# Experts' weights with neighbouring channels on one partition, later reciprocals, 64-row scatters

**Profiler page.** How to read it: one execution, slowest core, us unless ns; L and a number is a source line. 1 busy time by engine, 2 the same in 40 slices (tenths; PEclk the granted TensorE clock), 3 DMA queues, 4 the chain that set the end, 5 groups by cost and what they waited for, 6 DMA issues and landing times. The chain is left out here.

```text
span 2619.6 us, 35391 instructions
## 1 busy us (share of the span) xinstructions
PE 2321.5 (89%) x13533; PEld 1184.2 (45%) x13533; DVE 1427.1 (54%) x1694; ACT 1342.4 (51%) x1720; POOL 355.7 (14%) x309
## 2 busy tenths in 40 slices
PE   5999968999999999999999999969969998888890
PEld 3888833333333333333333333334456554454450
DVE  3434206787757788577784868838974111111122
ACT  2333236788877888778787888803311121111110
POOL 0000001100111000110001100043200222222220
PEclk7999978999999999999999999979989999999995
DMA  5444486201562005720056300077633999999987
GB/s 193 177 176 168 156 186 125 46 5 27 108 134 48 10 5 110 148 55 9 5 109 133 70 7 8 1 239 244 200 109 123 343 349 310 307 334 320 307 240 272
DMA packets 232069, 387.58 MB, mean 148 GB/s; under 512 B 26416, under 2 KB 109392, under 8 KB 231952
## 3 DMA queue, kind: packets, MB, share of 16 engines
q1 hardware_dynamic: 206544, 316.65, 40.7%
q0 software_dynamic: 21184, 60.93, 8.7%
q10 hardware_dynamic: 4224, 8.39, 0.8%
HBM read 291.75 MB, written 93.86 MB: 147 GB/s over the span
## 5 line engine op out<-in xcount | busy, mean ns | idle before, releaser
L649 ACT ACTIVATE at_w<-s_ps 128x1024 f32<-128x1024 f32 (+3 forms) x1152 | 1042.1, 954 | 302.2 <-PE s_ps L719 267.2
L677 DVE TENSOR_TENSOR at_acc<-at_acc,at_w 128x2048 f32<-128x2048 f32 x368 | 846.5, 2300 | 37.1 <-DVE at_acc L677 1.4
L719 PE MATMUL s_ps<-at_q_stack,at_k_stack 128*128 128x512 f32 (+3 forms) x2304 | 654.3, 406 | 21.4 <-DMA at_vals<-v_scratch 21.4
L719 PEld LDWEIGHTS s_ps<-at_q_stack,at_k_stack 128*128 128x128 f32 x2304 | 380.5, 189 | 509.1 <-ACT at_w L649 383.7
L735 PE MATMUL num_ps<-at_w,at_vals 128*32 128x512 f32 (+3 forms) x4608 | 576.5, 572 | 36.0 <-POOL at_w L700 21.4
L700 POOL TENSOR_SCALAR_AFFINE_SELECT at_w<-at_w 128x512 f32<-128x512 f32 x128 | 140.9, 1105 | 1338.1 <-ACT at_w L649 1337.6
L735 PEld LDWEIGHTS num_ps<-at_w,at_vals 128*32 128x32 f32 x4608 | 96.2, 108 | 250.2 <-issue 177.8
L686 DVE TENSOR_SCALAR at_dens<-den_ps 128x512 f32<-128x512 f32 x32 | 22.1, 692 | 274.7 <-PE den_ps L739 274.7
L1388 POOL DMA_INDIRECT acc_scratch<-e_y,e_to_rows x64 | 100.4, 1568 | 409.5 <-issue 222.8
L1453 DVE COPY e_to_rows<-add_at 128x1 uint32 x32 | 4.9, 154 | 247.4 <-POOLq L1395 247.2
L1052 PE MATMUL d_y_ps<-d_woT,d_oT 128*128 128x512 f32 x256 | 116.0, 608 | 10.8 <-POOL d_oT L878 10.8
(11 more groups left out here) (198 smaller groups left out, 2328.4 us busy)
## 6 DMA issues: line engine op xcount, KB each, us to landing
at_k_stack<-k_scratch SPq DMA_DIRECT2D x128, 256.0 KB, 5.2
at_q_stack<-q_scratch SPq DMA_DIRECT2D x128, 256.0 KB, 8.2
first_wg<-in_L_ffn_w_gate_dram SPq DMA_DIRECT2D x16, 1536.0 KB, 8.9
first_wu<-in_L_ffn_w_up_dram SPq DMA_DIRECT2D x16, 1536.0 KB, 12.7
first_wd<-in_L_ffn_w_down_dram SPq DMA_DIRECT2D x16, 1536.0 KB, 11.8
e_wg<-in_L_ffn_w_gate_dram SPq DMA_DIRECT2D x16, 1536.0 KB, 9.5
e_wu<-in_L_ffn_w_up_dram SPq DMA_DIRECT2D x16, 1536.0 KB, 13.4
e_wd<-in_L_ffn_w_down_dram SPq DMA_DIRECT2D x16, 1536.0 KB, 11.9
```

Source lines behind the costliest of these rows:

```text
L649: nc.scalar.activation(w[:, step % 4, 2 * half:2 * half + 2, q0:], s_ps[:, pair_banks(step, half), q0:], ACT.Relu, bias=SHIFT).then_inc(re ...
L677: nc.vector.tensor_tensor(total, prev, w[:, step % 4, :, :], ALU.add).then_inc(added, 1)
L719: last = nc.tensor.matmul(s_ps[:, banks.start + n, q0:], kst[:, h, j * P:(j + 1) * P], qst[:, i % 4, h, q0:], start=True, stop=True)
```

**Old kernel.**

- median of 3 runs: 2621.09 us (2616.62 to 2621.74)
- the profiled execution's own time: 2621.37 us
- its span: 2619.6 us
- TensorE busy: 2321.5 us, 89%
- VectorE, ScalarE, GpSimd busy: 1427.1, 1342.4, 355.7 us
- mean granted TensorE clock: 0.952
- 700 to 1100 us (attention): TensorE busy 376.8 of 400 us, DMA share 0.35
- 2000 to 2200 us (experts): TensorE busy 183.1 of 200 us, DMA share 0.99
- 2200 to 2400 us (experts): TensorE busy 181.6 of 200 us, DMA share 0.97

**Reference program.**

```python
w = jnp.where(causal, jax.nn.relu(scores - ATTN_THRESHOLD), 0.0)
w = w / (jnp.sum(w, axis=-1, keepdims=True) + EPS)
out = jnp.einsum('bhqk,bhkd->bhqd', w, v)
...
x_ec = xf[tok_ec]                                     # (64 experts, 64 slots, 512)
g = jax.nn.silu(jnp.einsum('ech,ehi->eci', x_ec, w_gate))   # w_gate, w_up (64, 512, 384)
u = jnp.einsum('ech,ehi->eci', x_ec, w_up)
y = jnp.einsum('eci,eih->ech', g * u, w_down)         # w_down (64, 384, 512)
contrib = (y * w_ec[..., None]).reshape(-1, h)
combined = jnp.zeros_like(xf).at[tok_ec.reshape(-1)].add(contrib)
sg = jax.nn.silu(xf @ w_sh_gate)
su = xf @ w_sh_up
combined = combined + sg * su @ w_sh_down
```

**Patch.** Every weight matrix of the experts and of the shared gate and up products is laid into SBUF so that a partition holds neighbouring rows of the matrix, `(p k)` in place of `(k p)`: one run of 6144 bytes per expert and partition instead of four of 1536 (three of 2048 for the down weights). The transposes that make the matching operands read every fourth (third) element of a row. The denominators of attention go to DRAM when a tile ends, come back spread over 128 partitions four steps later, and the reciprocal is taken nine steps after the tile's end instead of three. A scatter passes only the 64 rows of its own expert, and the slot lists need no mask for the other 64.

```diff
+def every(row, step, first):
+    return row.rearrange("p (n s) -> p n s", s=step)[:, :, first]
...
-        evacuated += [None, None, ("r", g, i, 0)]
+        evacuated += [(now + 4, ("c", g, i, 0)), (now + 9, ("r", g, i, 0))]
...
                 elif kind == "n":
                     sp.wait_ge(den_out, m + 1)
-                    if m >= 2:
-                        sp.wait_ge(rden_ready, m - 1)
                     for h in range(HG):
-                        sp.dma_start(few[b][h * CUT:(h + 1) * CUT, :], dens[h * HD:h * HD + 1, b, :]
-                            ).then_inc(few_in[b], 16)
+                        sp.dma_start(den_dram[m:m + 1, h * TT:(h + 1) * TT], dens[h * HD:h * HD + 1, b, :]
+                                     ).then_inc(dens_out[b], 16)
...
+                elif kind == "c":
+                    sp.wait_ge(dens_out[b], 16 * HG * (m // 2 + 1))
+                    if m >= 2:
+                        sp.wait_ge(rden_ready, m - 1)
+                    sp.dma_start(few[b][:, :], den_dram[m, :].rearrange("(p f) -> p f", p=P)).then_inc(few_in[b], 16)
...
-                        last = nc.tensor.transpose(misc[:, k, t * P:(t + 1) * P], xn[b][:, t, k * P:(k + 1) * P],
+                        last = nc.tensor.transpose(misc[:, k, t * P:(t + 1) * P], every(xn[b][:, t, :], KT, k),
...
     for w, src in ((wg, w_gate), (wu, w_up)):
-        sp.dma_start(w[:, :, :, :], src[bass.ds(n * 2, 2), :, :].rearrange("e (k p) i -> p e k i", p=P)
+        sp.dma_start(w[:, :, :, :], src[bass.ds(n * 2, 2), :, :].rearrange("e (p k) i -> p e k i", p=P)
...
-    sp.dma_start(wd[:, :, :, :], w_down[bass.ds(n * 2, 2), :, :].rearrange("e (f p) c -> p e f c", p=P)
+    sp.dma_start(wd[:, :, :, :], w_down[bass.ds(n * 2, 2), :, :].rearrange("e (p f) c -> p e f c", p=P)
...
+            done(nc.vector.tensor_tensor(tok[:, :], tok[:, :], spare[:, :], ALU.subtract))
+            done(nc.vector.scalar_tensor_tensor(tok[:, :], key[:, :], 0.0, tok[:, :], ALU.is_gt, ALU.mult))
+            done(nc.vector.tensor_tensor(tok[:, :], tok[:, :], spare[:, :], ALU.add))
             for b in range(2):
-                done(nc.vector.tensor_tensor(tok[:, :], tok[:, :], spare[:, :], ALU.subtract))
-                done(nc.vector.scalar_tensor_tensor(tok[:, :], key[:, :], 0.0, tok[:, :], ALU.is_gt, ALU.mult))
-                done(nc.vector.scalar_tensor_tensor(tok[:, :], tok[:, :], own[:, b:b + 1], spare[:, :],
-                                                    ALU.mult, ALU.add))
-                done(nc.vector.tensor_copy(add_at[:, b, 0:NE // 2], tok[:, :]))
-                done(nc.vector.tensor_scalar(tok[:, :], key[:, :], -1.0, float(T), ALU.mult, ALU.add))
+                done(nc.vector.tensor_copy(add_at[:, b, :], tok[b * CAP:(b + 1) * CAP, :]))
...
                         pool.indirect_dma_start(acc_dram, bass.IndirectOffsetOnAxis(
-                            ap=to_rows[b][:, one:1 + one], axis=0), y[b][:, :], None, bounds_check=T + P - 1,
+                            ap=to_rows[b][:, one:1 + one], axis=0), y[b][slots[one], :], None, bounds_check=T + P - 1,
...
-                    last = nc.tensor.transpose(x_ps[:, k, :], xg[b][:, k * P:(k + 1) * P], ident[:, :])
+                    last = nc.tensor.transpose(x_ps[:, k, :], every(xg[b][:, 0:C], KT, k), ident[:, :])
...
-                    last = nc.tensor.transpose(hT_ps[:, f * P:(f + 1) * P], hid[:, f * P:(f + 1) * P], ident[:, :])
+                    last = nc.tensor.transpose(hT_ps[:, f * P:(f + 1) * P], every(hid[:, :], FT, f), ident[:, :])
```

More of the change, by code:

```diff
@@ L375, in turn_columns @@
                 for k in range(KT):
-                    last = nc.tensor.transpose(turned[:, n % 2, k * P:(k + 1) * P],
-                                               rows[:, m, k * P:(k + 1) * P], ident[:, :])
+                    part = rows[:, m, k * P:(k + 1) * P] if m in (SA, CA) else every(rows[:, m, :], KT, k)
+                    last = nc.tensor.transpose(turned[:, n % 2, k * P:(k + 1) * P], part, ident[:, :])
                 last.then_inc(turned_ready, 1)
@@ L462, in attention_plan @@
 def attention_plan(NT):
-    plan, late, evacuated = [], [], []
+    plan, late, evacuated, now = [], [], [], 0
     for g in range(NG):
@@ L474, in attention_plan @@
                 if len(late) > 2:
-                    products(plan, evacuated, *late.pop(0))
+                    products(plan, evacuated, now, *late.pop(0))
                 plan.append(("t", g, i, j))
@@ L481, in attention_plan @@
                     plan.append(("l", g + 1, j // (2 * TB), 0))
[L482 to L485, removed]
+                evacuated.sort()
+                while evacuated and evacuated[0][0] <= now:
+                    plan.append(evacuated.pop(0)[1])
+                now += 1
                 lg, li, lj = late[0]
@@ L489, in attention_plan, with products @@
     for g, i, j in late:
-        products(plan, evacuated, g, i, j)
-    return plan + [e for e in evacuated if e]
+        products(plan, evacuated, now, g, i, j)
+    return plan + [e for _, e in sorted(evacuated)]
 def ends_chunk(i, j):
     return j < TB * i and ((j + 1) % CHUNK == 0 or j + 1 == TB * i)
-def products(plan, evacuated, g, i, j):
+def products(plan, evacuated, now, g, i, j):
     if j > 1 and ends_chunk(i, j - 2):
@@ L505, in products, with attention @@
         plan.append(("n", g, i, 0))
-        evacuated += [None, None, ("r", g, i, 0)]
-def attention(nc, k_dram, q_dram, v_dram, T, oT_dram, rden_dram, keep):
+        evacuated += [(now + 4, ("c", g, i, 0)), (now + 9, ("r", g, i, 0))]
+def attention(nc, k_dram, q_dram, v_dram, T, oT_dram, den_dram, rden_dram, keep):
     NT = T // TT
@@ L522, in attention @@
     PAIRS = 3
-    CUT = P // HG
     def step_of(g, i, j):
@@ L577, in attention @@
         o_out = [sem(f"o_out{b}") for b in range(2)]
+        dens_out = [sem(f"dens_out{b}") for b in range(2)]
         few_in = [sem(f"few_in{b}") for b in range(2)]
@@ L621, in _ @@
                     sp.wait_ge(den_out, m + 1)
+                    for h in range(HG):
+                        sp.dma_start(den_dram[m:m + 1, h * TT:(h + 1) * TT], dens[h * HD:h * HD + 1, b, :]
+                                     ).then_inc(dens_out[b], 16)
+                    sp.wait_ge(num_out, m + 1)
+                    sp.dma_start(oT_dram[g * P:(g + 1) * P, i * TT:(i + 1) * TT], o[:, b, :]).then_inc(o_out[b], 16)
+                elif kind == "c":
+                    sp.wait_ge(dens_out[b], 16 * HG * (m // 2 + 1))
                     if m >= 2:
                         sp.wait_ge(rden_ready, m - 1)
-                    for h in range(HG):
-                        sp.dma_start(few[b][h * CUT:(h + 1) * CUT, :], dens[h * HD:h * HD + 1, b, :]
-                            ).then_inc(few_in[b], 16)
-                    sp.wait_ge(num_out, m + 1)
-                    sp.dma_start(oT_dram[g * P:(g + 1) * P, i * TT:(i + 1) * TT], o[:, b, :]).then_inc(o_out[b], 16)
+                    sp.dma_start(few[b][:, :], den_dram[m, :].rearrange("(p f) -> p f", p=P)).then_inc(few_in[b], 16)
                 elif kind == "r":
@@ L683, in _ @@
                     if m >= 2:
-                        dve.wait_ge(few_in[b], 16 * HG * (m // 2))
+                        dve.wait_ge(dens_out[b], 16 * HG * (m // 2))
                     nc.vector.tensor_scalar(dens[:, b, :], den[:, :], ATT_EPS, None, ALU.add).then_inc(den_out, 1)
                 elif kind == "r":
-                    dve.wait_ge(few_in[b], 16 * HG * (m // 2 + 1))
+                    dve.wait_ge(few_in[b], 16 * (m // 2 + 1))
                     if m >= 2:
@@ L846, in _ @@
             sp.dma_start(w_shd[:, :, :], w_sh_down.rearrange("(f p) c -> p f c", p=P)).then_inc(down_in, 16)
-            sp.dma_start(shg[:, :, :], w_sh_gate.rearrange("(k p) i -> p k i", p=P)).then_inc(sh_in, 16)
-            sp.dma_start(shu[:, :, :], w_sh_up.rearrange("(k p) i -> p k i", p=P)).then_inc(sh_in, 16)
+            sp.dma_start(shg[:, :, :], w_sh_gate.rearrange("(p k) i -> p k i", p=P)).then_inc(sh_in, 16)
+            sp.dma_start(shu[:, :, :], w_sh_up.rearrange("(p k) i -> p k i", p=P)).then_inc(sh_in, 16)
             put_x1(0, 0)
@@ L1105, in _ @@
             for k in range(KT):
-                last = nc.tensor.transpose(misc[:, k, 0:NE], router_rows[:, k * P:(k + 1) * P], ident[0:NE, 0:NE])
+                last = nc.tensor.transpose(misc[:, k, 0:NE], every(router_rows[:, :], KT, k), ident[0:NE, 0:NE])
             last.then_inc(w_turned, 1)
@@ L1182, in slot_lists @@
         pairs = sb("pairs", [NE // 2, 2 * CAP])
-        key, tok, own = sb("key", [P, NE // 2]), sb("tok", [P, NE // 2]), sb("own", [P, 2])
+        key, tok = sb("key", [P, NE // 2]), sb("tok", [P, NE // 2])
         spare, sparei = sb("spare", [P, NE // 2]), sb("sparei", [P, NE // 2], mybir.dt.int32)
@@ L1199, in _ @@
             done = chained(pool, consts)
[L1200 to L1205, removed]
```

(9 more changed lines are left out.)

**Forecast.** It took serial scatters to bound the experts' stage and reciprocals awaiting small transfers to hold up attention. Terms: 2621 - 30 (experts) - 20 (reciprocals) + 2 (DRAM) - 3 (slot lists, last scatters) = 2570 us, between 2540 and 2602.

**After the run.** The kernel now needs 2.4% less time.

The changed kernel takes 2557.38 us (median of 3 runs, 2556.66 to 2558.05) against 2621.09 us: a ratio of 0.9762, 95% interval 0.9739 to 0.9784, so 64 us less. The mean granted TensorE clock rose from 0.952 to 0.962.

The account below looks back on a forecast made before the run.

Parts of the forecast that it names:

- That the chain of two serial scatters a pair sets the period of the experts' stage: Experts' stage: two scatters in succession, 7.6 us each from issue to landing, fill with their issues a pair's 17.4 us.
- That both the halved scatters and the long runs loosen that chain: Experts' stage: 64-row scatters land in 5 to 6 us, 6144-byte weight runs need a quarter of the descriptors; both loosen the chain.
- 30 us for the experts' stage, TensorE's wait and little more: Experts' stage: TensorE's own work becomes the bound, so its whole 33 us wait goes, less some clock loss: 30 us gained.
- A loss to the clock: Experts' stage: some loss to the clock, not sized separately, was deducted from TensorE's 33 us wait to give 30 us.
- 20 us for the late reciprocals: Attention: reciprocals nine steps later remove most of VectorE's 50.2 us wait; not all TensorE's 34.1 us depend on it: 20 us gained.
- 2 us for the way through DRAM at the end of attention: End of attention: one more transfer, where nothing hides it, costs 2 us.
- 1 us for the shorter slot lists: Slot lists: making them shorter saves about 1 us.
- 2 us for the last scatters: Last scatters: the change saves 2 us there.
- The strongest way to the slower side: Transposes: some 350 strided reads at 0.2 us more each cost TensorE 70 us, giving 2640 us; slower overall had chance 0.07.

**Why the prediction came out as it did.**

The forecast was 2570 us, between 2540 and 2602; measured were 2557.38. The main cause of the 64 us: two kinds of small transfers stood in the path of engines that take their work in order, and the change made one kind shorter (the scatters) and the other awaited later (the denominators). With the 64-row scatters alone the kernel took 2578.55 us against 2619.06, 40.5 us less; with the late reciprocals alone 2589.0, 30.1 us less; with both, without the layout, 2551.64 us against 2617.83. The third part, the layout of the weights, gave nothing: with it alone the kernel took 2634.14 us, 15 us more.

- **That the chain of two serial scatters a pair sets the period of the experts' stage** was right. In the kernel before GpSimd waits for nothing but its own scatters, apart from one wait at the start of the stage. With scatters of 64 rows alone their median landing went from 7.6 to 6.5 us, TensorE's wait for the hidden rows from 33.4 to 9.5 us, and the stage from 549.6 to 510.7 us. The forecast counted on a landing in 5 to 6 us. That was not reached and not needed: a chain just as long as the period is relieved by one microsecond a link.
- **That both the halved scatters and the long runs loosen that chain** was the step that failed. Weights in runs of 6144 bytes instead of 1536 and 2048, about a quarter of the packets, did lower the DMA engines' share, from 0.98 to 0.90 with the layout alone, but the stage took 559.5 us instead of 549.6. GpSimd waited 155.9 us for the first scatters of the pairs instead of 163.2, but 235.1 us for the second ones instead of 218.3, in sum 9.5 us more. The chain is made of latencies, and fewer packets did not shorten them. The DMA engines' work was no bound: with the layout alone they were busy for about 35 us less, an estimate from 0.98 of 540 and 0.90 of 550 us, and the stage was longer. Why the second scatters land later is not shown. That the long packets hold them up is argued from the packets' time, and from two kernels with short scatters that differ in nothing but the length of the packets, where a scatter landed in 6.8 and 6.4 us (medians) at the same time of the kernel, 2551.66 and 2551.64 us.
- **30 us for the experts' stage, TensorE's wait and little more,** was too low: 33.7 us in the stage with the layout's cost in it, 38.9 with the scatters alone. TensorE's idle time shrank by about what was counted, 33 us: from 44.5 us in 2010 to 2550 us before to 14.0 us in 2010 to 2512 us with the short scatters alone (33.4 to 9.5 us for the hidden rows, and 6.5 us for those of the shared expert went whole). The other term had the wrong sign. A loss to the clock was deducted, but the same work kept TensorE busy for 495.5 us at a granted clock of 0.96 before, and for 488.0 us at 0.99 with the short scatters: 7.5 us came back. Of the two levels, 1.2 and 2.4 GHz, TensorE spent more time on the upper one.
- **20 us for the late reciprocals** was the term that was mis-sized most: 30.1 us. The cause was right, as the delay alone, without the way through DRAM, took 2587.74 us: VectorE's wait in front of the reciprocal fell from 50.2 to 4.3 us in the changed kernel. The forecast supposed that the 34.1 us for which TensorE waited on sums hung only in part on it, and 24.7 of them went. What it put at nothing was TensorE's busy time in attention, which fell from 1250.85 to 1241.97 us for the same work, 8.9 us, with the granted clock at 1.00 instead of 0.99. Part of that shows around the longest wait: before, TensorE stood idle for 10.4 us until 401.5 us, and the granted clock of 380 to 420 us was 0.83; in the changed kernel it was 1.00. The two terms make 33.6 us, less 4 us of longer waits for the mask.
- **2 us for the way through DRAM at the end of attention** did not show: the last reciprocal starts 4.4 us after VectorE begins to copy the denominators, 4.3 before. The kernel with the same delay and no way through DRAM took 2587.74 us, the one with it 2589.0, no difference that their intervals let one see.
- **1 us for the shorter slot lists** did not come either. The experts' stage begins 0.3 us after ScalarE has copied the last shared tile, in the trace after as in the one before, and VectorE's lists are ready ahead of it in both. **2 us for the last scatters** came, as 3.9.
- **The strongest way to the slower side**, 0.2 us more for each of some 350 strided transposes, had the right mechanism at a third of the size: 0.07 us on the weight load and 0.01 on the matmul. With contiguous transposes and all else as in the change the kernel took 2551.66 us and its experts' stage 511.2 us instead of 515.9, so the strides cost about 5 us in the stage. The whole kernels' ratios, 0.9746 and 0.9762, have intervals that overlap. The Trainium skill (Advanced Engine Details and Errata, SBUF Cachelines) states that SBUF is read in lines of 16 bytes, and that a line needs at least two hits to absorb the latency of the memory. Every fourth element of 4 bytes makes one hit a line, and the traces agree: 0.211 us against 0.140.

**What to carry to other kernels.**

Look at what an in-order engine stands in front of. The small transfers of the denominators took up to 14.8 us to land when they were awaited three steps later, and up to 14.6 us when they were awaited nine steps later, but then they cost almost nothing. Where serial small transfers share the DMA engines with a stream of weights, shorten the serial ones; longer packets in the stream lowered the engines' busy share here and did not shorten the chain. Read a chain's cost from the sum of its waits, as a median landing can mislead: 0.9 us later by the median was 0.3 us a pair in the waits. A layout that helps transfers is paid for by whoever reads it, so ask first whether transfers bound the stage.

**What the runs showed of the hardware.**

- Longer packets beside scatters: with weights in packets of 6144 bytes a scatter of 128 rows landed in 8.5 us (median) instead of 7.6, though the 16 DMA engines were 0.90 busy instead of 0.98; GpSimd's waits for such scatters grew by 9.5 us in 30 pairs. Scatters of 64 rows landed in 6.8 us instead of 6.4.
- Half the rows don't halve a scatter: 6.5 us against 7.6, and its issue on GpSimd 1.45 us against 1.57. By an estimate from these two points, 64 rows more cost 1.1 us, so most of the time is not in the rows.
- A weight load of 128 x 128 float32 took 0.140 us contiguous, 0.211 us at every fourth element (16 bytes), 0.195 us at every third (12 bytes).
- A busy share of the DMA engines of 0.98 in the experts' stage before was no bound: with 0.90 the stage was 9.9 us longer, and with shorter scatters it was 38.9 us shorter at 0.96.
- TensorE's granted clock was 0.83 in 380 to 420 us, where the engine stood idle for 10.4 us until 401.5, and 1.00 in the same stretch without that wait.
